# Ternary weight codes in one VectorE and one ScalarE pass, and k and v turned token-major by transposing DMAs, in an eight-core layer kernel

### Which function is being tuned?

```python
# first phase: gated delta rule, per sequence of 4096 tokens, H = 1024
mixed = hidden_states @ W_qkv.T                      # 2048 channels
mixed = silu(causal_depthwise_conv(mixed, conv_w))   # kernel size 4
z = hidden_states @ W_z.T
beta = sigmoid(hidden_states @ W_b.T)
g = -exp(A_log) * softplus(hidden_states @ W_a.T + dt_bias)
q, k, v = split(mixed, [512, 1024])                  # 8 heads of 64, 8 of 64, 16 of 64
# q and k are repeated for 16 heads; a scan over the tokens:
S = S * exp(g_t)
delta = (v_t - S @ k_t) * b_t
S = S + k_t * delta
o = S @ q_t
# then o * silu(z), RMS norm per head, @ W_out.T, residual, layer norm: x
...
# second phase: feed-forward with ternary weights and int8 activations
scale = 1.0 / clip(mean(abs(w)), 1e-05)
wq = clip(round(w * scale), -1.0, 1.0) / scale       # codes -1, 0, 1
xq = clip(round(x * 127 / max(abs(x))), -128, 127)   # per token
x = layernorm(x + bitlinear(silu(gate(x)) * up(x), w_down))
```

### What does the change do?

The rounding of a weight block (scale, add 12582912) moves from ScalarE to VectorE and is done in place; ScalarE then subtracts the same number within the activation `Sign`, whose result is the code, in fp8. The two VectorE passes that subtracted and capped are gone, with their buffers. The units `kvk` and `kvv` are gone from TensorE's program and from the turn of the PSUM banks, with ScalarE's copies. Instead SyncE issues, in every second slot, one transposing DMA of k and two of v, each 128 x 1024 in bf16, for the next two tiles; `ktm` and `vtm` hold two tiles, in the order in which the transfer leaves them, and GpSimd's products with k become four instructions of half the size, in place of two.

```diff
...
@@ -231,8 +233,8 @@
     NY = sA("NY", [128, 2048], BF16)
     Nt = sA("Nt", [128, 1024], BF16)
     NtL = sA("NtL", [128, 1024], BF16)
-    ktm = sA("ktm", [128, 512], BF16)
-    vtm = sA("vtm", [128, 1024], BF16)
+    ktm = sA("ktm", [128, 1024], BF16)
+    vtm = sA("vtm", [128, 2048], BF16)
     KL = sA("KL", [128, 1024], BF16)
     KB = sA("KB", [128, 1024], BF16)
     Pn = sA("Pn", [128, 1024], BF16)
@@ -250,7 +252,6 @@
     ones = sA("ones", [128, 128], F32)
     sgs = sA("sgs", [128, 100], F32)
     wblk = [sA("wblk%d" % i, [128, 1024], F32) for i in range(5)]
-    wcap = [sA("wcap%d" % i, [128, 1024], BF16) for i in range(2)]
     w8o = [sA("w8o%d" % i, [128, 1024], F8) for i in range(3)]
     esA.close()
 
@@ -341,11 +342,11 @@
 
     def unit_order(t):
         seq = [("qkv", t, 0), ("E", t + 1, 0), ("E", t + 1, 1)] + [("tot", m, 0) for m in tot_at(t)] + [
-               ("conv", t, 0), ("kvk", t + 1, 0), ("qkv", t, 1), ("ba", t, 0)] + [("z", tau, 0) for tau in z_tiles(t)] + [
+               ("conv", t, 0), ("qkv", t, 1), ("ba", t, 0)] + [("z", tau, 0) for tau in z_tiles(t)] + [
                ("qkv", t, 2), ("conv", t, 1), ("QK", t + 1, 0), ("QK", t + 1, 1), ("conv", t, 2)] + [
                ("z", tau, 1) for tau in z_tiles(t)] + [
                ("qkv", t, 3), ("OUT", t - 1, 0), ("NT", t + 1, 0), ("OUT", t - 1, 1),
-               ("st", t, 0), ("conv", t, 3), ("kvv", t + 1, 0)]
+               ("st", t, 0), ("conv", t, 3)]
         ok = {"qkv": has_item, "conv": has_item, "ba": has_ba, "st": has_ba, "tot": lambda m: True}
         return [u for u in seq if (ok[u[0]](u[1]) if u[0] in ok else has_tile(u[1]))]
 
@@ -407,6 +408,14 @@
 
     def head(buf, p, b, base=0):
         return buf[rows(b), base + p * 64: base + (p + 1) * 64]
+
+    def khead(buf, p, b):
+        h, blk, r = p // 8, (p // 2) % 4, p % 2
+        return buf[rows(b), (blk * 4 + h * 2 + r) * 64:(blk * 4 + h * 2 + r + 1) * 64]
+
+    def vtok(tau, p, b):
+        o = (p // 2) * 256 + (tau % 2) * 128 + (p % 2) * 64
+        return vtm[rows(b), o:o + 64]
 
     def heads(ap, n):
         return ap.rearrange("p (h c) -> p h c", h=n)
@@ -441,7 +450,7 @@
         if kind == "abs":
             e.wait_ge(s_wab, n + 1)
         else:
-            e.wait_ge(s_wmn, n + 1)
+            e.wait_ge(s_w8, n + 1)
 
     def sync_load(e, k):
         if not 0 <= k < len(WLIST):
@@ -457,7 +466,7 @@
             return
         for j in range(0 if k == 0 else k + 3, k + 4):
             sync_load(e, j)
-        for _, n in blocks(t, i, 3, ("tern",)):
+        for _, n in blocks(t, i, 2, ("tern",)):
             m, r = divmod(n, 32)
             e.wait_ge(s_w8, n + 1)
             e.dma_start(out=w8_d[m, :, r * 1024:(r + 1) * 1024], in_=w8o[n % 3][:]).then_inc(s_w8s[n % 3], 16)
@@ -477,6 +486,29 @@
         for c in (2 * i, 2 * i + 1):
             e.dma_start(out=(wg8 if m == 0 else wu8)[:, c * 4096:(c + 1) * 4096],
                         in_=w8_d[m, :, c * 4096:(c + 1) * 4096]).then_inc(s_w8l[m], 16)
+
+    def sync_k(e, t):
+        g = (t + 1) // 2
+        if t % 2 == 0 or not 0 <= g < NG:
+            return
+        for k in (0, 1):
+            wait_emptied(e, ("conv", 2 * g - 3, k))
+        e.wait_ge(s_kb, 2 * g)
+        o = (g % 2) * 4096
+        e.dma_start(out=ktm[:].rearrange("p (i c) -> p i c", i=8), in_=qkvs[:, o + 1024:o + 2048],
+                    transpose=True).then_inc(s_ktm, 16)
+
+    def sync_v(e, t):
+        g = (t + 1) // 2
+        if t % 2 == 0 or not 0 <= g < NG:
+            return
+        for u in ((2 * g - 3, 2), (2 * g - 3, 3), (2 * g - 2, 0), (2 * g - 2, 1)):
+            wait_emptied(e, ("conv",) + u)
+        e.wait_ge(s_pw, 4 * g)
+        o = (g % 2) * 4096 + 2048
+        for i in range(2):
+            e.dma_start(out=vtm[:, i * 1024:(i + 1) * 1024].rearrange("p (i c) -> p i c", i=8),
+                        in_=qkvs[:, o + i * 1024:o + (i + 1) * 1024], transpose=True).then_inc(s_vtm, 16)
 
     def sync_slot(e, t):
         if t == -1:
@@ -495,6 +527,7 @@
             if p >= 1:
                 wait_filled(e, ("OUT", p - 1, 1))
             e.dma_start(out=hnfm[:].rearrange("p (i c) -> p i c", i=8), in_=hn[:], transpose=True).then_inc(s_hnf, 16)
+        sync_k(e, t)
         sync_w(e, t, 2)
         if has_tile(t):
             if t >= 2:
@@ -506,6 +539,7 @@
         sync_codes(e, t, 2)
         sync_w(e, t, 4)
         sync_codes(e, t, 3)
+        sync_v(e, t)
         sync_w(e, t, 5)
 
     def sync_phase1(e):
...
@@ -678,17 +713,22 @@
             pool_xload(e, t // 2 + 2)
         pool_gate(e, t - 1)
         if has_tile(t):
-            wait_emptied(e, ("kvk", t, 0))
+            e.wait_ge(s_ktm, 16 * (t // 2 + 1))
             e.wait_ge(s_ex, t // 2 + 1)
-            kv = heads(ktm[:], 8).unsqueeze(2).broadcast_to([128, 8, 2, 64])
-            lam = tt16(EX, t, 0, 96).rearrange("p (j r) -> p j r", r=2).unsqueeze(3).broadcast_to([128, 8, 2, 64])
-            wbv = tt16(wb, t, 0, 32).rearrange("p (j r) -> p j r", r=2).unsqueeze(3).broadcast_to([128, 8, 2, 64])
-            e.tensor_tensor(out=KL[:].rearrange("p (j r c) -> p j r c", j=8, r=2), in0=kv, in1=lam,
-                            op=ALU.mult).then_inc(s_kl, 1)
+            kv = ktm[:].rearrange("p (b a h c) -> p a b h c", b=4, a=2, h=2)[:, t % 2]
+            kv = kv.unsqueeze(3).broadcast_to([128, 4, 2, 2, 64])
+            lam = tt16(EX, t, 0, 96).rearrange("p (h b r) -> p b h r", h=2, b=4).unsqueeze(4).broadcast_to([128, 4, 2, 2, 64])
+            wbv = tt16(wb, t, 0, 32).rearrange("p (h b r) -> p b h r", h=2, b=4).unsqueeze(4).broadcast_to([128, 4, 2, 2, 64])
+            for h in range(2):
+                r = e.tensor_tensor(out=KL[:].rearrange("p (b h r c) -> p h b r c", b=4, h=2, r=2)[:, h], in0=kv[:, :, h],
+                                    in1=lam[:, :, h], op=ALU.mult)
+            r.then_inc(s_kl, 1)
             e.wait_ge(s_ku, 2 * t)
             e.wait_ge(s_wb, t // 2 + 1)
-            e.tensor_tensor(out=KB[:].rearrange("p (j r c) -> p j r c", j=8, r=2), in0=kv, in1=wbv,
-                            op=ALU.mult).then_inc(s_kb, 1)
+            for h in range(2):
+                r = e.tensor_tensor(out=KB[:].rearrange("p (b h r c) -> p h b r c", b=4, h=2, r=2)[:, h], in0=kv[:, :, h],
+                                    in1=wbv[:, :, h], op=ALU.mult)
+            r.then_inc(s_kb, 1)
             e.wait_ge(s_sf, 2 * t)
             e.tensor_tensor(out=heads(Sf[:], 8), in0=heads(Sf[:], 8),
                             in1=gam(t, 0).unsqueeze(2).broadcast_to([128, 8, 64]), op=ALU.mult).then_inc(s_sg, 1)
@@ -870,29 +910,6 @@
         e.matmul(gbank(u), lhsT=TG[:], rhs=gtri[:, h * 512:(h + 1) * 512], start=True,
                  stop=True).then_inc(filled(u), 1)
 
-    def u_kvk(e, tau):
-        u = ("kvk", tau, 0)
-        if u not in unit_at:
-            return
-        wait_bank_free(e, u)
-        for t, k in ((2 * (tau // 2) - 3, 0), (2 * (tau // 2) - 3, 1)):
-            wait_emptied(e, ("conv", t, k))
-        for m in range(4):
-            r = e.transpose(gbank_bf(u)[:, m * 128:(m + 1) * 128], in_=qkv_ch(tau, 4 + m), identity=identB[:])
-        r.then_inc(filled(u), 1)
-
-    def u_kvv(e, tau):
-        u = ("kvv", tau, 0)
-        if u not in unit_at:
-            return
-        wait_bank_free(e, u)
-        g2 = 2 * (tau // 2)
-        for t, k in ((g2 - 3, 2), (g2 - 3, 3), (g2 - 2, 0), (g2 - 2, 1)):
-            wait_emptied(e, ("conv", t, k))
-        for m in range(8):
-            r = e.transpose(gbank_bf(u)[:, m * 128:(m + 1) * 128], in_=qkv_ch(tau, 8 + m), identity=identB[:])
-        r.then_inc(filled(u), 1)
-
     def u_QK(e, tau, hf):
         u = ("QK", tau, hf)
         if u not in unit_at:
@@ -991,17 +1008,17 @@
         e.wait_ge(s_rd[hf], 6 * t + 6)
         if hf == 0:
             e.wait_ge(s_kl, t + 1)
-            wait_emptied(e, ("kvv", t, 0))
+            e.wait_ge(s_vtm, 32 * (t // 2 + 1))
         for s in range(8):
             p = 8 * hf + s
             for b in range(2):
-                e.matmul(Fp[rows(hf), b * 512 + s * 64: b * 512 + (s + 1) * 64], lhsT=head(KL, p, b),
+                e.matmul(Fp[rows(hf), b * 512 + s * 64: b * 512 + (s + 1) * 64], lhsT=khead(KL, p, b),
                          rhs=NY[rows(b), p * 128 + 64:(p + 1) * 128], start=True, stop=True)
         for s in range(8):
             p = 8 * hf + s
             for b in range(2):
                 r = e.matmul(Fp[rows(b), (4 + hf) * 512 + s * 64:(4 + hf) * 512 + (s + 1) * 64],
-                             lhsT=NY[rows(b), p * 128 + 64:(p + 1) * 128], rhs=head(vtm, p, b), start=True, stop=True)
+                             lhsT=NY[rows(b), p * 128 + 64:(p + 1) * 128], rhs=vtok(t, p, b), start=True, stop=True)
         r.then_inc(s_pw, 1)
 
     def pe_PS(e, t, b):
@@ -1032,7 +1049,7 @@
             for s in range(8):
                 p = 8 * hf + s
```

(62 more changed lines are left out.)

### What does the profiler show before the change?

One profiled execution on the slowest core, in us unless ns is written; L12 is line 12 of the kernel. 1 busy time (PEld: TensorE's weight loads), 2 busy tenths in 40 slices (PEclk: granted clock), 3 DMA queues, 4 the chain that ended last, 5 costly groups with the idle time before them and its releaser, 6 DMA issues.

```text
span 2773.3 us, 76893 instructions; the slowest of 8 cores (2755.0 to 2773.3 us)
## 1 busy us (share of the span) xinstructions
PE 2493.7 (90%) x29398; PEld 1438.6 (52%) x29398; DVE 1906.5 (69%) x3163; ACT 1240.2 (45%) x1748; POOL 844.3 (30%) x766
## 2 busy tenths in 40 slices
PE   5888989888898988898647999999999999999998
PEld 3566666666666666565423344444444444444443
DVE  2467678777778778888856866666666666666664
ACT  3666677666667667666322222222222222222221
POOL 3355456555556555555325600000000000000000
PEclk8999999999999999999768999999999999999999
DMA  9443444454444344443535223322232223223222
GB/s 174 125 116 90 125 121 125 129 141 112 128 133 134 107 141 115 136 117 94 179 129 129 46 77 82 75 80 73 73 54 76 76 76 81 77 76 73 54 62 69
DMA packets 283235, 282.96 MB, mean 102 GB/s; under 512 B 211328, under 2 KB 231936, under 8 KB 282368
## 3 DMA queue, kind: packets, MB, share of 16 engines
q1 hardware_dynamic: 278992, 262.25, 34.0%
q0 software_dynamic: 3888, 15.80, 3.5%
HBM read 197.31 MB, written 46.14 MB: 88 GB/s over the span
## 4 chain that ended last, share of the span: by engine, by line
PE 80%; DVE 9%; issue 7%; DMA 1%; ACT 1%; DVEq 1%; POOL 0%; POOLq 0%; ACTq 0%; SPq 0%
PE Fp L1116 15%; PE Fp L1109 15%; PE Fp L1123 12%; PE Gp L798 8%; PE Fp L976 5%; PE Gp L828 5%; PE Gp L941 4%; PE Gp L815 3%; PE Gp L870 2%; PE Fp L984 2%; PE Gp L1123 2%; DVE x1t L1357 1%; PE Fp L1014 1%; PE Fp L1003 1%; DVE Sb L1314 1%
## 5 line engine op out<-in xcount | busy, mean ns | idle before, releaser
L1828 ACT ACTIVATE sil<-Fp,xsc 128x512 f32<-128x512 f32 x256 | 175.5, 686 | 827.9 <-PE Fp L1109 807.0
L1109 PE MATMUL Fp<-wg,xqfm 128*128 128x512 fp8e4 x2048 | 487.7, 381 | 20.2 <-DMA xqfm<-xq 19.2
L1116 PE MATMUL Fp<-wu,xqfm 128*128 128x512 fp8e4 x2048 | 487.4, 381 | 11.8 <-DVE h L1477 11.8
L780 POOL TENSOR_TENSOR lnvo<-lnvo,mhalf 128x1 f32<-128x1 f32 x32 | 18.0, 564 | 1181.4 <-DVE lnvo L1564 1181.4
L1477 DVE SCALAR_TENSOR_TENSOR h<-Fp,xsc,sil 128x512 f32<-128x512 f32 x256 | 191.7, 749 | 235.6 <-PE Fp L1116 223.2
L1109 PEld LDWEIGHTS Fp<-wg,xqfm 128*128 128x128 bf16 x2048 | 201.2, 98 | 265.6 <-issue 26.7
L1116 PEld LDWEIGHTS Fp<-wu,xqfm 128*128 128x128 bf16 x2048 | 200.9, 98 | 256.7 <-issue 17.8
L798 PE MATMUL Gp<-xfm,wqkvT 128*128 128x256 bf16 x2048 | 250.9, 277 | 41.8 <-ACT qkvs L1670 27.0
L798 PEld LDWEIGHTS Gp<-xfm,wqkvT 128*128 128x128 bf16 x2048 | 193.5, 99 | 72.8 <-issue 44.9
L1263 DVE CAST NY<-Fp 128x512 bf16<-128x512 f32 x192 | 132.2, 688 | 100.9 <-PE Fp L984 100.8
L1811 ACT ACTIVATE h<-h,mgc,hsc 128x1024 f32<-128x1024 f32 x128 | 149.8, 1230 | 114.6 <-DVE hsc L1491 114.6
(11 more groups left out here) (194 smaller groups left out, 4527.9 us busy)
## 6 DMA issues: line engine op xcount, KB each, us to landing
wblk<-w SPq DMA_DIRECT2D x192, 512.0 KB, 4.6
x1t<-x SPq DMA_DIRECT2D x32, 512.0 KB, 5.5
x1s<-x1t SPq DMA_DIRECT2D x32, 512.0 KB, 2.9
x1g<-x1s SPq DMA_DIRECT2D x32, 512.0 KB, 3.8
ot<-x1s SPq DMA_DIRECT2D x32, 512.0 KB, 4.0
out<-ot SPq DMA_DIRECT2D x32, 512.0 KB, 2.8
w8s<-w8o SPq DMA_DIRECT2D x96, 128.0 KB, 3.7
xfm<-xT POOLq DMA_DIRECT2D x15, 512.0 KB, 6.8
```

The lines of the kernel that those rows point to most:

```text
L1109: r = e.matmul(psg, lhsT=xqfm[:, xb + ic * 128: xb + (ic + 1) * 128], rhs=wg8[:, ic * INNER + cc * 512: ic * INNER + (cc + 1) * 512], star ...
L1116: r = e.matmul(psu, lhsT=xqfm[:, xb + ic * 128: xb + (ic + 1) * 128], rhs=wu8[:, ic * INNER + cc * 512: ic * INNER + (cc + 1) * 512], star ...
L1828: e.activation(out=sil[:, (cc % 2) * 512:(cc % 2) * 512 + 512], in_=psg, func=AF.Silu, scale=xsc[:, 4 + 2 * (t % 2):5 + 2 * (t % 2)]).then ...
```

### What were the times without the change?

| | |
|---|---|
| time, median of 3 runs | 2775.95 us (2772.76 to 2777.64) |
| the profiled execution's own time | 2774.81 us |
| its span (slowest core) | 2773.3 us (cores 2755.0 to 2773.3 us) |
| TensorE matmuls busy | 2493.7 us (90%) |
| VectorE busy | 1906.5 us (69%) |
| ScalarE busy | 1240.2 us (45%) |
| GpSimd busy | 844.3 us (30%) |
| the core's DMA engines, hardware queue | 34.0% of their time |
| chain that ended last | TensorE 80%, VectorE 9%, issue 7%, DMA 1%, ScalarE 1% |

### What did the forecast say?

The prediction took TensorE to set the pace in the first phase, with short waits for VectorE and ScalarE. From 2776 us it took 30 us for the transposes and 10 us for VectorE's passes: 2736 us, range 2700 to 2768.

### Faster or slower?

Run time went up by 2.7%.

The changed kernel takes 2850.97 us (median; 2848.2 to 2853.08 us) against 2776.07 us: the ratio is 1.0271, with a 95% interval of 1.0253 to 1.0289. It is 75 us slower, where it was forecast to be 40 us faster. In some executions the cores of one die ran at a lower granted clock and took longer; the ratios with their intervals leave these out, the medians do not.

A forecast was written before the change was run, and what follows sets the result against it.

The forecast's parts named there:

- The step that failed: ScalarE in the first phase: one pass for one and two evictions a tile fewer, with no term in the sum.
- A second step that failed: GpSimd in the first phase: two more instructions a tile, off the path, with no term in the sum.
- The way to the other side that was named: VectorE's block loads queue on SyncE behind k and v waits: 0.8 us for 96 blocks, 2813 us; slower had 0.10.
- The transposes off TensorE: First phase: twelve transposes a tile removed, 25 us of chain and 42 us of bank waits; 45% of 67 us, 30 us.
- The passes of VectorE: First phase: one pass for two saves 0.3 to 0.7 us for each of 96 blocks; a fifth gives 10 us.

### Why was the prediction wrong: ScalarE stood before Sign, and TensorE behind it?

**The main cause.** ScalarE and VectorE each go through a program of their own in order, and a slot is the part of it for one tile. The change makes a ScalarE instruction (`Sign`, which turns a rounded weight block into codes in 1.15 us) wait for a VectorE pass (the rounding of that block) that comes later in VectorE's slot than `Sign` does in ScalarE's. In the old kernel ScalarE came first (scale, then VectorE's two passes), and waited for nothing there. In the new one it stood 306.4 us over the run before `Sign`, and the evictions that follow in its program, its copies out of the PSUM banks, were late for TensorE. With `Sign` moved one place later in ScalarE's program, and nothing else changed, the kernel took 2730 us in place of 2851 us, and ScalarE's wait before `Sign` fell to 45.1 us. With the new passes but the transposes left on TensorE it was 2899 us, and 2753 us with `Sign` moved. So the stall costs 121 us in the whole change and 146 us without the transposing DMAs; it is more than the 75 us by which the kernel got slower.

**How a stall of 3 us becomes more.** The whole change and the same with `Sign` later run the same 29014 matmuls. TensorE stands 321.0 us in the one and 247.3 us in the other; that is 74 of the 124 us between the two spans. The other 50 us are the same matmuls taking longer: 2526.8 us busy against 2476.7 us. Half of it is in the convolution's 1024 matmuls, 168.6 us against 143.5 us. With the transposes left on TensorE it is much the same: the badly placed `Sign` makes TensorE stand 98 us longer and be busy 50 us longer. In the slow kernel the granted clock was 0.50, the level of 1.2 GHz, in the 4 us after a stretch in which TensorE had been busy 1.01 us of 4, and it was 0.87 from 400 to 1000 us, against 0.95 to 0.96 with `Sign` later. The Trainium skill, "TensorE: Matmul & The Clock Gate", section "HAM oscillation — how this bites in real kernels", tells of a loop in which each tile's wait puts TensorE back to the low clock so that every tile starts cold; the trace agrees, with the clock falling to 0.50 behind a wait of 2.99 us for an eviction and at the same place of the two tiles before. How the 50 us divide between the lower clock and anything else was not measured: with the transposes on TensorE the same 50 us came with a smaller fall, from 0.98 to 0.93 (400 to 1000 us).

**The step that failed.** The prediction said of ScalarE only that it has one pass for one and loses two evictions a tile, and gave that no term in its sum. That is true of its busy time, 1240.2 us before and 1174.6 us after, and it missed where in the two programs the passes stand; the term that it put at nothing was 121 us. It had counted each pass by its duration; that the dependency had changed its direction, from VectorE waiting for ScalarE to ScalarE waiting for VectorE, was in the diff. The Trainium skill, "TensorE: Matmul & The Clock Gate", section "Architectural detail: the array is 16× 32×32, not 1× 128×128", has it that ScalarE and VectorE are "strict FIFO"; the trace agrees, as an eviction whose bank TensorE had filled by 1080.70 us ran only at 1086.28 us, behind `Sign` at 1084.18 us.

**A second step that failed, a smaller one.** The prediction had GpSimd's two more instructions a tile off the path. GpSimd's four products with k took 4.2 us a tile where two had taken 3.8 us, and it went from 0% to 5% of the chain that ended last; with `Sign` later it still had 3%. VectorE, which needs a factor of the RMS norm (`rsm`) from GpSimd before it scales the normalized output `hn`, stood for it 30.5 to 31.3 us over the run in the three kernels with the transposing DMAs and the scaling in its old place, and 7.3 to 13.2 us in the three without them. So the wait came with the transposing DMAs; which part of that edit brings it is not shown. With `Sign` later and `hn` scaled one step later, the wait was 3.2 us, GpSimd had 0% of the chain, and the core spans at like granted clock were 14 us shorter (medians 2702.5 and 2716.3 us).

**The way to the other side that was named.** It was that VectorE would stand for its loads of weight blocks, at 2813 us. VectorE didn't: it was idle 0.4 us before its rounding passes in the whole run, and the loads took 4.8 us to land in the median, 4.6 us before. The time ended on that side, but by another mechanism and 38 us further out.

**The transposes off TensorE, forecast at 30 us.** The waits that were to vanish did: TensorE's waits for ScalarE to empty the convolution's bank, 11.9 us from 900 to 1300 us before, are not in that stretch of the changed kernel. Beside the new passes in their good place the transposing DMAs gave 23 us, from 2753 to 2730 us; beside the badly placed passes 48 us, from 2899 to 2851 us. Beside the old passes they gave nothing: 2790 us, 15 us more than before, in a kernel that also had to free its weight buffers one pass later. So the waits vanished as forecast, and what that is worth depends on what else sets the pace. Why it gave nothing beside the old passes is open: TensorE was busy only 2 us less there with 384 matmuls fewer, and stood 17 us more. VectorE's wait for GpSimd is one candidate; taking it away was worth about 14 us beside the new passes, and was not tried beside the old ones.

**The passes of VectorE, forecast at 10 us.** One pass of 747 ns stands for two of 814 and 678 ns (900 to 1084 us), so that 0.75 us was saved a block, just above the 0.3 to 0.7 us assumed; over the run VectorE's busy time fell by 60 us (1906.5 to 1847.0 us). Well placed, the new passes alone gave 22 us, twice the forecast. Both forecast terms together were 40 us, and the kernel with `Sign` later gained 45 us. That the sum comes so near is partly luck: one term was 12 us too small and the other 7 us too large, and GpSimd's wait is in neither.

### What carries over to other kernels?

When a change swaps which of two in-order engines goes first, look up where each half stands in its engine's program before adding up durations: the consumer has to stand later than the producer, by more than the producer's usual delay, or it holds back everything behind it. An engine that is half idle, as ScalarE was here (busy 45% of the span before and 41% after), can still be the one that stalls the kernel; if the pace-setter's new waits name its evictions, ask for its own waits next. A consumer with no hurry, such as a store of precomputed codes, belongs a place later, at the price of holding its buffer a little longer.

### What did the runs show of the hardware that was not expected?

- Waits of 1 to 3 us for ScalarE's evictions, some two in a tile of 44 us, went with a granted clock of TensorE of 0.87 (400 to 1000 us), where it was 0.95 to 0.96 in the kernel with `Sign` later, and the same matmuls were busy 50 us longer. With the transposes on TensorE and `Sign` in the same bad place, where TensorE stood even more (359.6 us in all against 321.0 us), the clock was 0.93 in that stretch. So the fall to 0.87 is not from the waits alone.
- `Sign` brought no table load of its own: ScalarE loads a table 98 times (47 + 16 + 16 + 16 + 3), at 1283 ns each, in the kernel before and in the one after.
- A transposing DMA of 128 x 1024 in bf16 between SBUF buffers landed 3.5 us (k) and 3.9 us (v) after its issue in the median of the whole run, beside weight loads at 4.8 us, and the profile shows no engine waiting for k or v.
